# MoE routing stage: ScalarE orders its copies, counts and sigmoids anew, and GpSimd multiplies row numbers into the marks

## What was changed

It has four parts. ScalarE copies all transposed rows of batch b before it makes any of the second counts (k = 1) of batch b + 1; before, half of those counts stood ahead of the copies. The third counts (k = 2) all stand behind the router's sigmoid (`scores`), and the large sigmoid of batch b + 1 (`sigmoids`) stands behind the fourth counts (k = 3) instead of ahead of them. The multiplication of `mark_q` by the row numbers leaves VectorE for GpSimd in batches 0 to 2 (12 of 16); the last batch keeps it on VectorE (`mark_last`). And `mark(dve, p, 2)` stands ahead of `search_step(b + 1, 3)`.

```diff
--- before.py
+++ after.py
@@ -376,7 +376,7 @@
             dve.wait_ge(S["ranks_ready"], b + 1)
             if b:
                 dve.wait_ge(S["marks_p_ready"], b * RT)
-                dve.wait_ge(S["marks_q_ready"], b * RT)
+                dve.wait_ge(S["parts_found"], b * RT)
             ranks = bank[RANKB[b]][:, RANKS].rearrange("p (a g e) -> p a g e", a=2, e=E)
             ch.step(v.tensor_tensor(key[:, :, :], ranks[:, 1, :, :], slot_basef[:, :].unsqueeze(1).to_broadcast([P, RT, E]), ALU.add))
             ch.step(v.tensor_tensor(key[:, :, :], key[:, :, :], ranks[:, 0, :, :], ALU.add))
@@ -405,12 +405,21 @@
                 dve.wait_ge(S["marks_summed"], b)
             nc.vector.tensor_tensor(mark_q[:, g, :, :], upto[:, 0:2 * E].unsqueeze(1).to_broadcast([P, TOP_EXPERTS, 2 * E]),
                                     part_of[:, g, :].unsqueeze(2).to_broadcast([P, TOP_EXPERTS, 2 * E]), ALU.is_equal).then_inc(S["parts_found"], 1)
-            dve.wait_ge(S["parts_found"], n + 1)
-            nc.vector.tensor_scalar(mark_q[:, g, :, :], mark_q[:, g, :, :], row_idf[:, n:n + 1], None, ALU.mult).then_inc(S["marks_q_ready"], 1)
+
+        def name_rows(pool, b, g):
+            n = RT * b + g
+            pool.wait_ge(S["parts_found"], n + 1)
+            nc.gpsimd.tensor_scalar(mark_q[:, g, :, :], mark_q[:, g, :, :], row_idf[:, n:n + 1], None, ALU.mult).then_inc(S["marks_q_ready"], 1)
 
         def mark(dve, b, g):
             mark_slots(dve, b, g)
             mark_parts(dve, b, g)
+
+        def mark_last(dve, b, g):
+            n = RT * b + g
+            mark(dve, b, g)
+            dve.wait_ge(S["parts_found"], n + 1)
+            nc.vector.tensor_scalar(mark_q[:, g, :, :], mark_q[:, g, :, :], row_idf[:, n:n + 1], None, ALU.mult).then_inc(S["marks_q_ready"], 1)
 
 
         phase = stack.enter_context(ExitStack())
@@ -564,9 +573,14 @@
 
                         nc.gpsimd.tensor_scalar(acc[:, b * RT + i, :], x_sb[:, i, :], coefA[:, i:i + 1], coefB[:, i:i + 1],
                                                 ALU.mult, ALU.add).then_inc(S["base_ready"], 1)
+                    if b >= 2:
+                        for g in range(RT):
+                            name_rows(pool, b - 2, g)
                     if b >= 1:
                         for c in range(SC):
                             s_low(pool, b - 1, c)
+                for g in range(RT):
+                    name_rows(pool, B - 2, g)
 
             @block.tensor
             def _(pe):
@@ -750,7 +764,6 @@
                 sigmoids(0)
                 convert_high(act, 0)
                 nth = 1
-                first, second = range(0, RT // 2), range(RT // 2, RT)
                 for b in range(B):
                     p = b - 1
                     more = b + 1 < B
@@ -778,21 +791,19 @@
                     root(nth, slice(0, 3 if more else 1))
                     if more:
                         counts(b + 1, 0, range(RT))
-                        counts(b + 1, 1, first)
                     for i in range(RT):
                         transposed_rows(b, i)
                     if more:
-                        counts(b + 1, 1, second)
-                        counts(b + 1, 2, first)
+                        counts(b + 1, 1, range(RT))
                     act.wait_ge(S["logits_ready"], b + 1)
                     nc.scalar.activation(scores[:, :, :], bank[MISC][:, 0:RT * E].rearrange("p (i e) -> p i e", e=E),
                                          ACT.Sigmoid).then_inc(S["scores_ready"], 1)
                     if more:
-                        counts(b + 1, 2, second)
-                        sigmoids(b + 1)
+                        counts(b + 1, 2, range(RT))
                         if p < 0:
                             convert_high(act, 1)
                         counts(b + 1, 3, range(RT))
+                        sigmoids(b + 1)
                         s_silu(act, b, 0)
                         counts(b + 1, 4, range(RT))
                         s_silu(act, b, 1)
@@ -1092,10 +1103,10 @@
                     if p >= 0 and more:
                         s_add(dve, p, 3)
                     if more:
-                        search_step(b + 1, 3)
                         if p >= 0:
                             mark(dve, p, 2)
-                        else:
+                        search_step(b + 1, 3)
+                        if p < 0:
                             convert_low(dve, 1)
                         if b == 0:
                             dve.wait_ge(S["rows_stored"], 16)
@@ -1364,13 +1375,13 @@
                 find_keys(dve, ch, b)
                 s_product(dve, b, 1)
                 count_tiles()
-                mark(dve, b, 0)
-                mark(dve, b, 1)
+                mark_last(dve, b, 0)
+                mark_last(dve, b, 1)
                 s_product(dve, b, 2)
                 find_slots()
-                mark(dve, b, 2)
+                mark_last(dve, b, 2)
                 s_product(dve, b, 3)
-                mark(dve, b, 3)
+                mark_last(dve, b, 3)
                 round_uses()
                 list_tiles()
                 list_rows()
```

## The program it belongs to

```python
# layer 1
sim = jnp.einsum('bhnd,bhmd->bnm', Q, K) / (jnp.sqrt(jnp.float32(d)) * H)
topk_vals = jax.lax.top_k(sim, k)[0]                 # k = int(512 * 0.3)
sparse_mask = (sim >= topk_vals[:, :, -1:]).astype(sim.dtype)
A_learned = jax.nn.sigmoid(sim) * sparse_mask
A_learned = (A_learned + jnp.swapaxes(A_learned, -1, -2)) * 0.5
x = x + (1.0 - gamma) * layernorm(x) + gamma * A_learned
# layer 2, on h = layernorm(x), E, K = 32, 8
scores = jax.nn.sigmoid(h @ router_w)
...                                                  # 4 of 8 groups, then 8 experts a row
gate = jax.lax.ragged_dot(xs, w_gate, group_sizes)
up = jax.lax.ragged_dot(xs, w_up, group_sizes)
down = jax.lax.ragged_dot(jax.nn.silu(gate) * up, w_down, group_sizes)
routed = (down[unsort].reshape(T, K, H) * tkw[..., None]).sum(axis=1)
shared = jax.nn.silu(h @ sw_gate) * (h @ sw_up) @ sw_down
x = x + routed + shared
```

## Baseline

| what | value |
|---|---|
| median of 3 runs | 1008.54 us (1004.34 to 1008.83) |
| the profiled execution, its time and its span | 1008.62 us, span 1006.7 us |
| mean granted TensorE clock of the profiled execution | 0.936 |
| busy, share of the span: PE, DVE, ACT, POOL | 90%, 57%, 50%, 46% |
| 0 to 320 us: DVE busy tenths in slices of 25 us | 5878889888886 |
| chain that ended last, largest lines | PE L259 47%, PE L1491 5%, PE L1482 3% |

### Profiler output for the unedited kernel

How to read it: one execution, slowest core, us unless ns; L and a number is a source line. 1 busy time by engine, 2 the same in 40 slices (tenths; PEclk the granted TensorE clock), 3 DMA queues, 4 the chain that set the end, 5 groups by cost and what they waited for, 6 DMA issues and landing times.

```text
span 1006.7 us, 21960 instructions
## 1 busy us (share of the span) xinstructions
PE 910.2 (90%) x4596; PEld 489.8 (49%) x4597; DVE 575.9 (57%) x1265; ACT 499.8 (50%) x991; POOL 460.7 (46%) x348
## 2 busy tenths in 40 slices
PE   4368798898968999999999999999999999999994
PEld 1143454545434555554555555555555555555542
DVE  5878889888886443447353454444456455463221
ACT  4386482842224544456454455544566455473331
POOL 1131122210042466565666665646565564666653
PEclk9568878798979999999999999999999999999998
DMA  5122030111328678788878788788797888877754
GB/s 155 42 96 65 1 108 32 43 45 43 111 92 283 137 165 187 175 181 215 185 199 179 182 180 214 149 222 175 170 240 182 235 187 232 181 181 130 149 109 77
DMA packets 90267, 149.25 MB, mean 148 GB/s; under 512 B 9648, under 2 KB 46768, under 8 KB 90224
## 3 DMA queue, kind: packets, MB, share of 16 engines
q0 software_dynamic: 33120, 80.64, 40.1%
q1 hardware_dynamic: 57104, 68.13, 21.0%
HBM read 101.55 MB, written 47.20 MB: 148 GB/s over the span
## 4 chain that ended last, share of the span: by engine, by line
PE 56%; issue 6%; DVE 3%; DVEq 2%; ACTq 2%; ACT 2%; DMA 1%; POOL 0%; SPq 0%; POOLq 0%
PE bank L259 47%; PE bank L1491 5%; PE bank L1482 3%; ACT gu L241 2%; ACTq L1156 2%; DVEq L1156 2%; DMA stage_dn<-in_L_ffn_w_down_dram 1%; DVE gu L248 1%; DVE hid L1392 1%; DVE dn L251 0%; DVEq L248 0%; ACTq L241 0%; DVE mark_p L399 0%; DVE mark_q L406 0%; POOL out_dram L1199 0%
## 5 line engine op out<-in xcount | busy, mean ns | idle before, releaser
L259 PE MATMUL bank<-gu,xgT 128*128 x1764 | 404.8, 379 | 1.4 <-DVE xgT L1384 1.4
L1199 POOL DMA_INDIRECT out_dram<-y,ids_i x145 | 241.3, 1664 | 231.7 <-DMA out_dram<-y,ids_i 164.0
L1384 DVE TENSOR_TENSOR xgT<-bank,xgT 128x512 f16<-128x512 f32 x148 | 102.3, 692 | 285.1 <-ACT xgT L1242 244.2
L259 PEld LDWEIGHTS bank<-gu,xgT 128*128 128x128 f16 x1764 | 172.5, 98 | 176.8 <-issue 1.8
L259 PE MATMUL bank<-dn,hT 128*128 x870 | 211.7, 379 | 0.9
L1187 POOL DMA_INDIRECT xg<-xrows,ids_i x153 | 165.3, 1081 | 69.2 <-issue 43.3
L1242 ACT CAST xgT<-bank 128x512 f16<-128x512 f32 x148 | 86.7, 587 | 133.9 <-issue 125.3
L1267 ACT ACTIVATE y<-bank 128x512 f32<-128x512 f32 x145 | 87.2, 601 | 113.5 <-PE bank L259 91.0
L259 PEld LDWEIGHTS bank<-dn,hT 128*128 128x128 f16 x870 | 84.9, 98 | 75.2 <-issue 7.8
L1248 ACT ACTIVATE silu<-bank 128x256 f32<-128x256 f32 x147 | 56.0, 381 | 97.2 <-PE bank L259 87.3
L1392 DVE SCALAR_TENSOR_TENSOR hid<-bank,xg,silu 128x256 f32<-128x256 f32 x147 | 70.7, 481 | 58.3 <-ACT silu L1248 51.6
(11 more groups left out here) (219 smaller groups left out, 806.5 us busy)
## 6 DMA issues: line engine op xcount, KB each, us to landing
stage_gu<-in_L_ffn_w_gate_dram SPq DMA_DIRECT2D x32, 512.0 KB
stage_gu<-in_L_ffn_w_up_dram SPq DMA_DIRECT2D x32, 512.0 KB
stage_dn<-in_L_ffn_w_down_dram SPq DMA_DIRECT2D x32, 512.0 KB
x_sb<-in_x_dram SPq DMA_DIRECT2D x4, 1024.0 KB, 7.0
xrows<-adj SPq DMA_DIRECT2D x4, 1024.0 KB, 4.2
out_dram<-acc SPq DMA_DIRECT2D x4, 1024.0 KB, 4.7
xg<-xrows,ids_i POOLq DMA_INDIRECT x153
out_dram<-y,ids_i POOLq DMA_INDIRECT x145
```

The costliest lines, as they stand in the source:

```text
L259: last = nc.tensor.matmul(out_ap, stationary(a, c), moving(w, c), start=(c == 0 and (a, w) == parts[0]), stop=(c == chunks - 1 and (a, w) ...
L1199: g_.indirect_dma_start(out, bass.IndirectOffsetOnAxis(ap=ids_i[:, t:t + 1], axis=0), y[:, t % YS, :], None, compute_op=ALU.add).then_inc( ...
L1384: v.tensor_tensor(xgT[:, s, 1, :, :], bank[XB[s]][:, :].rearrange("p (k t) -> p k t", k=KC), xgT[:, s, 0, :, :], ALU.subtract).then_inc(S[ ...
```

## On the chip

About level: a run takes 0.27% less time than it did.

The changed kernel takes 1005.13 us (median of 22 runs) against 1007.86 us for the kernel before (22 runs). The ratio is 0.9973, with a 95% interval of 0.9961 to 0.9986: faster by about 2.7 us, and less than half a per cent.

What follows compares the result with a forecast made beforehand. The first stage was taken as bound by VectorE, nearly always busy and alternating with ScalarE; the second, TensorE's, as untouched. About 1.1 us each in batches 1 and 2 and 0.3 us in batch 0: 2.5 us off 1008.5, 1006.0 us, range 1002.5 to 1009.5.

Steps and rivals of the forecast that it cites:

- The multiplications: Twelve moved off VectorE, 4.2 us: batch 3's four give nothing, the other eight at most 2.8 us, inside the passes' gain.
- Batch 0's pass: First stage, pass of batch 0: taken as 0.3 us shorter.
- the strongest way to a slower time: Sigmoid ahead of silu delays fifth counts, GpSimd's last marks come late: about 2 us in three passes, 1014.5 us; slower 0.06.
- Batch 2's pass: First stage, pass of batch 2: ends about 1.1 us earlier, the multiplications' gain included.
- The forecast step: Copies first bring rows, logits and scores about 1.2 us earlier, taking most of VectorE's 1.3 us wait for the scores.
- Batch 1's pass: First stage, pass of batch 1: ends about 1.1 us earlier, like batch 2's.
- Batch 3's pass: TensorE sets this pass, with no idle time before its sum of marks; four multiplications, 1.4 us, give nothing.
- GpSimd hands over its last marks late: Part of the slower case: TensorE idles; with the sigmoid's delay about 2 us a pass in three passes, 1014.5 us.

## Looking back

### Why the prediction was right in its direction and sum, and where its steps were off

**The main cause.** The change is faster because of ScalarE's new order: the transposed rows are copied first, so that the router's scores and TensorE's sums come earlier for VectorE, and a wait for a transfer no longer stands in the search of batch 1. With that order and the moved mark alone, and all multiplications back on VectorE, the kernel took 1003.19 us against 1008.6 (ratio 0.9953, 0.993 to 0.9977), and its four passes from batch 0 to the end of the first stage took 233.0 us, as with the full change (232.9 and 233.0 us in two traces), against 237.8 and 237.5 us for the kernel before. With the rows copied first and nothing else changed, the passes took 233.6 us. The moved mark was not tried by itself.

**The multiplications: right that they give next to nothing, with one term missing.** The prediction held that the twelve multiplications moved to GpSimd give nothing on top, because VectorE then waits for ScalarE's counts instead. Moved by themselves they took the passes from 237.5 to 237.8 us down to 236.8, at most 1 us for 4.2 us of work, and the time didn't change measurably (ratio 0.999, 0.9973 to 1.0007); on top of ScalarE's order they gave nothing that the traces show. The waits for the counts did grow: from 6.0 to 7.0 us with the multiplications alone, and to 9.7 us with the full change. What the prediction didn't have is that GpSimd takes back about half. VectorE's busy time fell by only 2.1 to 2.3 of the 4.2 us when the multiplications alone were moved, because an operation of VectorE beside which one starts gets up to 0.4 us longer, about what one multiplication had cost VectorE.

**Batch 0's pass: mis-sized.** It was taken as 0.3 us, without a reason, and gave 1.7 to 2.0 us in the two traces of the change. The step that failed was to leave out what the large sigmoid waits for in this pass. ScalarE's timeline in the kernel before, with the first of the fourth counts behind the sigmoid:

```profile
70.60 0.72 ACT L719 ACTIVATE junk<-sim,mid 128x512 bf16<-128x512 f32 x1 [0.95 <-DVE mid L883]
...
73.83 0.28 ACT L788 ACTIVATE scores<-bank 128x128 f32<-128x128 f32 x1 [0.41 <-PE bank L637]
...
77.25 1.91 ACT L733 ACTIVATE adj<-sim 128x2048 f32<-128x2048 f32 x1 [1.74 <-DMA xrows<-adj]
...
81.91 0.71 ACT L719 ACTIVATE junk<-sim,mid 128x512 bf16<-128x512 f32 x1
```

And in the changed kernel:

```profile
69.74 1.28 ACT L799 ACT_TABLE_LOAD   x1
71.03 0.28 ACT L799 ACTIVATE scores<-bank 128x128 f32<-128x128 f32 x1
...
78.09 0.71 ACT L733 ACTIVATE junk<-sim,mid 128x512 bf16<-128x512 f32 x1
...
80.91 1.89 ACT L747 ACTIVATE adj<-sim 128x2048 f32<-128x2048 f32 x1
```

The sigmoid writes `adj`, from which batch 0's rows were still being stored. Before, ScalarE stood 1.74 us for that transfer, ahead of the fourth counts. In the changed kernel the sigmoid comes later and doesn't wait, though ScalarE stands 1.12 us for a load of weights ahead of the fourth counts (nothing in the second trace). The fourth counts start 20.8 us into the pass instead of 24.1, and the last guess 1.5 us earlier. With the rows ahead alone the sigmoid stayed where it was, ScalarE stood 1.95 us there, and the pass took 63.6 us, no less than the 63.4 of before; in all four traces in which the sigmoid had moved the wait was gone, and the pass took 60.8 to 61.7 us. Part of the gain is given back: the sigmoid now delays the fifth counts, for which VectorE waits 2.09 instead of 0.32 us. The prediction had named such a delay, in every pass, as the strongest way to a slower time; in the passes of batches 1 and 2 that wait is 0.46 us.

The scores come earlier in this pass too, as no third counts stand ahead of them: by 2.8 us, of which 0.5 us stand ahead of the pass, and VectorE's wait for them falls from 3.58 to 0.76 us. But in the second trace of the change that wait was 2.24 us, and the pass was only 0.2 us longer (61.67 against 61.44 us). So the scores were not what set it. The sigmoid's place and that of the third counts were not tried apart; the moved mark doesn't exist in this pass.

**Batch 2's pass: the mechanism right, the size off.** About 1.1 us was forecast, and 2.6 and 2.8 us came in the two traces. The forecast step itself came out: the last guess starts 28.4 us into the pass instead of 29.4, 1.0 us earlier. The rest came from a wait that the sum didn't look at: before, VectorE stood 1.88 us for TensorE's one-column sum of `few`, behind the gate and up matmuls of the shared expert; after, the wait is 0.49 us. TensorE comes to those matmuls earlier for two reasons. The rows come 1.3 us earlier, and the router's matmuls behind them ran faster. The kernel before, where they follow a stand of 2.00 us for the rows, and the changed one:

```profile
191.13 6.88 PE L637 MATMUL bank<-rw,under 128*128 128x32 f32 x32
```

```profile
184.99 4.48 PE L651 MATMUL bank<-rw,under 128*128 128x32 f32 x32
```

The granted clock over them was 0.50 before and 0.79 after, and in the second trace of the change they took 3.66 us. So the scores came 3.1 us earlier in the pass (12.8 instead of 15.9 us), where the prediction had 1.2 us.

**Batch 1's pass: the size off, the other way.** Here too 1.1 us was forecast, by a wait read in batch 2. In this pass VectorE had waited only 0.71 and 0.45 us for the scores in the two traces of before, and its wait for the second counts grew by 0.8 us, so that nothing was left of the forecast step. The pass gave 2.0 us in one trace of the change and 0.1 us in the other, and with the multiplications on VectorE it was 0.9 us longer than before. What sets these apart is TensorE's granted clock over 48 gate and up matmuls: 1.00, 0.86 and 0.78, at 10.52, 12.21 and 13.45 us.

**Batch 3's pass: right that nothing is gained, the reason only half right.** It was forecast that TensorE sets this pass. It took 55.1 us in one trace of the change against 55.2 us before. But with the new order TensorE is early and stands 1.18 us for VectorE's `acc`, which comes 21.7 us into the pass, and 21.6 us with the multiplications on VectorE: four of VectorE's operations got about 0.4 us longer beside GpSimd's four multiplications. In the other trace, where TensorE came earlier still, it also stood 1.59 us for GpSimd's last marks, its next 24 matmuls ran at a granted clock of 0.76, and the pass took 56.8 us. The prediction had also named, as a way to a slower time, that GpSimd hands over its last marks late. That is thus real in that execution, but that wait was over before VectorE let the matmuls go, 22.5 us into the pass in both traces; what the pass lost was the clock.

**The sum.** The time, 1005.1 us for a forecast of 1006.0, is close, but partly by luck: forecast were 2.5 us off the first stage, which lost 4.5 to 4.9 us. The medians differ by only 2.7 us (ratio 0.9973, 0.9961 to 0.9986). Between them stands the second stage, which the change does not touch and which took 708.9, 709.4, 711.1, 711.5, 711.9, 712.4, 714.9 and 716.8 us in eight traces of before, after and the variants. It moves by more than the whole effect. Whether the change also makes it a little longer, by the time at which it starts, stays open: the order alone and the variant with the last four multiplications on VectorE measured ratios of 0.9953 and 0.995, whose intervals fit the full 4.5 to 4.9 us, and that of the change doesn't quite.

### What to carry to other kernels

Where two engines hand a search back and forth, look for what stands in program order between a producer and the consumer that waits longest: a reordering of the same work on ScalarE was worth all of the gain, and taking 4.2 us of work off the busiest engine at most 1 us, since its waits grew and its other operations got longer. Before moving an instruction, read what it waits for itself: a wait for a transfer holds up all that stands behind it, and can be over by the time the instruction comes later. Take the whole list of waits of a stage into the sum, not only the ones next to the moved instructions, and read each pass by itself: a wait of 1.30 us in one batch was 0.45 to 0.71 us in another. And read a small effect from points inside the trace that lie before the noisy part: the sum of the four passes repeated within 0.3 us, while the whole time needed 22 runs to show 2.7 us. A single pass is less sure than that sum, as one moved by 1.8 us between two traces of the same kernel.

### What the runs showed of the hardware that was not expected

A multiplication of 128x512 f16 takes GpSimd 1.56 us in the passes of batches 1 and 2, and 2.2 to 2.5 us in that of batch 3, where VectorE works beside it without a pause, against 0.35 us for most of them on VectorE. GpSimd in batch 3's pass, one multiplication and then three in a row, second trace of the change:

```profile
243.56 2.45 POOL L412 TENSOR_SCALAR mark_q<-mark_q,row_idf 128x512 f16<-128x512 f16 x1 [21.10 <-DVE mark_q L406]
248.71 6.68 POOL L412 TENSOR_SCALAR mark_q<-mark_q,row_idf 128x512 f16<-128x512 f16 x3 [2.70 <-DVE mark_q L406]
```

Beside its start a VectorE operation gets 0.2 to 0.4 us longer, even one of 128x4 elements (0.60 instead of 0.17 us). The Trainium skill's page "SBUF — State Buffer", section "🔬 SBUF: two separate sides", says that VectorE and GpSimd share a pair of SBUF ports as an exclusive lock: where a VectorE operation in a 2-port mode or with two SBUF inputs meets one of GpSimd, the one that starts first holds it for its whole instruction, and the other is blocked. The trace agrees that both get slower beside each other, but not on how long: the VectorE operation with 0.60 us started 0.09 us behind a multiplication of 1.56 us and was done 0.87 us before its end. The measurement decides here.

TensorE's granted clock differed between executions of the same program at the same place. In the pass of batch 3 it was 1.00 over the 32 sums of marks and 0.76 over the next 24 matmuls, after TensorE had stood 2.8 us in three waits; in the other trace, after a stand of 1.18 us alone, it stayed at 1.00. In the pass of batch 1, after the same stand of 2.5 us, it was 1.00 in one trace and 0.86 in the other. With the levels at 1.2 and 2.4 GHz, the matmuls at 0.76 and 0.86 ran partly at the lower one; that cost 1.67 us in the first case and 1.69 us in the second. What makes the clock fall is not shown by these runs.
